# The order of GpSimd's output stores and scatters in a two-layer expert kernel

## The edit

GpSimd's order of work from the fourth block's scatters on is another. Outputs 1 to 4 go out between and behind the scatters of block 3, ahead of the root of block 4; outputs 5 to 10 go out ahead of the scatters of block 4, and outputs 11 to 14 alternate with those. Each engine does the same operations as before; only their order on GpSimd differs.

```diff
             root1(10)
             scatter(3, 0, 2)
             root2(10)
-            scatter(3, 2, 8)
+            scatter(3, 2, 4)
+            store_out(1)
+            scatter(3, 4, 6)
+            store_out(2)
+            scatter(3, 6, 8)
+            store_out(3)
+            store_out(4)
             root_time(4)
-            store_out(1)
-            store_out(2)
-            scatter(4, 0, 1)
-            store_out(3)
-            scatter(4, 1, 4)
-            for w in range(4, 33):
+            for w in range(5, 11):
+                store_out(w)
+            for i in range(4):
+                scatter(4, i, i + 1)
+                store_out(11 + i)
+            for w in range(15, 33):
                 store_out(w)
             gather_y()
             for w in range(33, NW2):
```

## The computation

```python
# layer 0, by sample
h = gelu(einsum('bsh,bhi->bsi', x, Wi[expert]) + bi)
o = einsum('bsi,bih->bsh', h, Wo[expert]) + bo
x = layernorm(o + x) * gamma[expert] + beta[expert]
# layer 1, by token
h = layernorm(x) * ln_g + ln_b
h = (h - mean over time) * rsqrt(var over time + 1e-8)
h = h * gamma_of(subject) + beta_of(subject)
probs = softmax(h @ router_w)
gates, idx = top_k(probs, 2); gates /= gates.sum(-1)
eout_e = relu(h @ exp_w1[e] + exp_b1[e]) @ exp_w2[e] + exp_b2[e]
return x + sum over the two experts of gate * eout
```

## Where the time went without the edit

| | before |
|---|---|
| median of 3 runs | 186.08 us (184.56 to 188.19) |
| profiled execution, time | 184.05 us |
| profiled execution, span | 182.3 us |
| TensorE matmul (PE) busy | 153.8 us, 84% |
| VectorE (DVE) busy | 122.8 us, 67% |
| ScalarE (ACT) busy | 94.4 us, 52% |
| GpSimd (POOL) busy | 111.6 us, 61% |
| output stores, line 603 | 39 times, 963 ns mean, 37.6 us |
| scatters, line 598 | 32 times, 990 ns mean, 31.7 us |
| mean granted TensorE clock | 0.963 of full |

### One profiled run, no edit

One profiled execution on the slowest core, in us unless ns is written; L12 is line 12 of the kernel. 1 busy time (PEld: TensorE's weight loads), 2 busy tenths in 40 slices (PEclk: granted clock), 3 DMA queues, 4 the chain that ended last, 5 costly groups with the idle time before them and its releaser, 6 DMA issues.

```text
span 182.3 us, 5187 instructions
## 1 busy us (share of the span) xinstructions
PE 153.8 (84%) x1306; PEld 147.8 (81%) x1306; DVE 122.8 (67%) x569; ACT 94.4 (52%) x311; POOL 111.6 (61%) x168
## 2 busy tenths in 40 slices
PE   6995799999999989699969999999989999993000
PEld 6785699999999988689959999999879999992000
DVE  5649668778988999779958876654345646554083
ACT  3128625577759429654737465656456565660000
POOL 8971016454886989888587553777777764666000
PEclk9999999999999999999999999999999999999555
DMA  3999954999941187468668475967889874071594
GB/s 67 264 272 327 398 181 120 176 326 359 343 131 33 34 250 237 97 159 210 179 148 228 149 193 178 244 167 220 260 241 258 253 220 131 32 260 46 152 390 165
DMA packets 33949, 36.89 MB, mean 202 GB/s; under 512 B 4104, under 2 KB 23376, under 8 KB 33792
## 3 DMA queue, kind: packets, MB, share of 16 engines
q1 hardware_dynamic: 30528, 30.04, 59.5%
q0 software_dynamic: 2912, 6.44, 10.4%
q10 hardware_dynamic: 480, 0.08, 0.2%
HBM read 28.83 MB, written 7.71 MB: 200 GB/s over the span
## 4 chain that ended last, share of the span: by engine, by line
PE 52%; DMA 13%; SPq 8%; POOL 7%; DVE 7%; issue 5%; ACT 5%; ACTq 1%; DVEq 0%; POOLq 0%
PE bank L1495 15%; PE bank L1510 14%; PE bank L1416 7%; PE bank L1398 6%; DMA pairs<-pair_rows 3%; DMA win_w<-in_L_cond_Wi_dram 3%; SPq L353 3%; POOL pair_rows L598 3%; POOL root L585 3%; DMA pair_rows<-rows,slot 3%; DMA o_all<-o_rows 2%; PE bank L1485 2%; PE bank L1413 2%; ACT hidden L1141 2%; SPq L363 2%
## 5 line engine op out<-in xcount | busy, mean ns | idle before, releaser
L1201 ACT ACTIVATE hidden<-bank,b_c 128x128 f32<-128x128 f32 x156 | 44.3, 369 | 30.8 <-PE bank L1495 30.7
L603 POOL DMA_INDIRECT o_rows<-weighted,dest x39 | 37.6, 963 | 16.5 <-DVE weighted L961 10.0
L1495 PE MATMUL bank<-h_t,win_w 128*128 128x128 f32 x312 | 41.6, 276 | 0.4 <-DVE h_t L939 0.4
L1510 PE MATMUL bank<-w_sb,hidden 128*128 x312 | 41.5, 277 | 0.2 <-issue 0.2
L598 POOL DMA_INDIRECT pair_rows<-rows,slot x32 | 31.7, 990 | 14.7 <-issue 8.6
L1495 PEld LDWEIGHTS bank<-h_t,win_w 128*128 128x128 f32 x312 | 38.0, 192 | 0.7 <-DVE h_t L939 0.6
L1510 PEld LDWEIGHTS bank<-w_sb,hidden 128*128 128x128 f32 x312 | 37.8, 192 | 0.8 <-issue 0.7
L1141 ACT ACTIVATE hidden<-bank,bi_c 128x128 f32<-128x128 f32 x88 | 24.4, 375 | 12.2 <-PE bank L1398 12.2
L958 DVE TENSOR_TENSOR biased<-bank,b_all 128x128 f32<-128x128 f32 x39 | 11.3, 290 | 23.5 <-PE bank L1510 22.7
L1398 PE MATMUL bank<-x_t,win_w 128*128 (+1 forms) x176 | 22.9, 278 | 3.2 <-DVE x_t L735 2.1
L1398 PEld LDWEIGHTS bank<-x_t,win_w 128*128 128x128 f32 x176 | 21.0, 192 | 3.6 <-issue 2.2
(11 more groups left out here) (227 smaller groups left out, 216.9 us busy)
## 6 DMA issues: line engine op xcount, KB each, us to landing
win_w<-in_L_cond_exp_w_dram SPq DMA_DIRECT2D x39, 256.0 KB
win_w<-in_L_cond_Wi_dram SPq DMA_DIRECT2D x22, 256.0 KB
pairs<-pair_rows SPq DMA_DIRECT2D x39, 65.0 KB
wo_sb<-in_L_cond_Wo_dram SPq DMA_DIRECT2D x8, 256.0 KB, 6.2
w_sb<-in_L_cond_exp_w_dram SPq DMA_DIRECT2D x8, 256.0 KB
o_all<-o_rows SPq DMA_DIRECT2D x4, 512.0 KB, 5.5
y_rows<-y SPq DMA_DIRECT2D x11, 128.0 KB
o_all<-in_x_dram SPq DMA_DIRECT2D x4, 256.0 KB, 5.2
```

Of the source, the lines that this page charges most:

```text
L603: pool.indirect_dma_start(o_rows, bass.IndirectOffsetOnAxis(dest[:, w:w + 1], 0), weighted[:, w % OUTS, :], None).then_inc(o_stored[w % OU ...
L1201: A.activation(hidden[:, w % 3, ft * P:(ft + 1) * P], bank[w % 2][:, ft * P:(ft + 1) * P], ACT.Relu, bias=b1_flat[:, bass.ds(bias, FT)][:, ...
L1495: last = mm(bank[w % 2][:, ft * P:(ft + 1) * P], win_w[:, (NW + w) % RING, ft * P:(ft + 1) * P], h_t[:, w % 3, :], start=True, stop=True)
L1510: last = mm(bank[3 + w % 2][:, 0:D], hidden[:, w % 3, ft * P:(ft + 1) * P], w2_sb[:, bass.ds(expert, FF)][:, ft * D:(ft + 1) * D], start=( ...
```

## Timing with the edit

Slower: a run takes 5.3% more time than it did.

The changed kernel is slower: 1.0533 times the time before, with a 95% interval of 1.0451 to 1.0616. The median of ten runs is 197.3 us (193.67 to 203.01) against 185.71 us (184.21 to 189.69). The ratio compares only the faster executions of each kernel, the medians take all ten, and the profiled execution of the changed kernel isn't one of its faster ones. 1.0533 times 185.71 is 195.6 us. The profiled execution took 197.79 us with a span of 196.0, against 184.05 and 182.3.

A forecast was written before the change was run, and what follows sets the result against it. The prediction took a relay as the bound: GpSimd's last scatter, SyncE's load of window 21's pairs, then TensorE. 186.1 plus 8.4 for the late scatter less 0.8 in landing gave 193.6 us, range 190.2 to 196.4.

The forecast's parts named there:

- The relay from scatter to pairs to the end: Block 4's last scatter gates window 21's pairs in SyncE's queue, then window 25's and TensorE; next to no slack.
- The rival: Waits in SyncE's queue hide behind loads made ahead and it catches up; about 187 us, chance 0.06 for within 2%.
- The root's delay: On GpSimd, four stores at about 1.26 us each, less 1.72 us idle, make block 4's root 3.3 to 3.5 us late.
- The sum: Whole kernel: 186.1 us before, plus 8.4 for the late last scatter, less 0.8 in landing; 193.6 us predicted.
- the lateness of the last scatter: On GpSimd, block 4's last scatter starts at about 125.4 us against 116.96, 8.4 us late.
- a gain in landing: In SyncE's less crowded queue the pairs may land half a microsecond to one sooner; 0.8 us taken off.
- about 3 us longer: Film, routing and TensorE behind block 4's root wait this much more; TensorE's own 3 us lie inside the scatter's delay.
- Nothing came back at the end: At the kernel's end GpSimd already keeps up with TensorE, so stores sent early shorten nothing.
- Outputs 5 to 10: Six GpSimd stores ahead of block 4's scatters more than fill the 4.27 us wait for slots, ending at 116.2.

The follow-up runs named there:

- the first trace: Profiled execution of the changed kernel as first measured against the kernel before; that execution took 197.79 us.
- the second trace: The changed kernel run again, unaltered, on the chip of the run with 16 added products: 196.04 us, ratio 1.0512 to the kernel before.

## Review

### Why the prediction was right, with one term missing

**The main cause.** GpSimd's stores of finished outputs, moved ahead, delay two things that TensorE needs next. The root of the last block of tokens, from which the film and then the routing are computed, came 3.3 us late. The last of this block's four scatters, which put its (token, expert) pairs into memory, came 10.6 us late. The pairs of window 21 can be loaded only when that scatter has landed, and SyncE's queue issues the loads behind it in order. The last projection of the loop came 11.7 us late, counted from the first scatter of the block before. Along TensorE these are 2.9 us at the routing, 2.8 of half clock behind it, 4.4 up to the pairs of window 25 (it waited 5.4 us for pairs, against 1.2) and 1.6 of half clock behind that wait.

With only the scatters late the kernel took 193.24 us, and with only the root late 191.76, against 185.13 before on the same chip. By the traces the last projection came 6.4 and 3.9 us late in these two, and 11.7 and 9.7 in two traces of the whole change. The medians are 8.1, 6.6 and, for the whole, 9.5 to 11.6 us over. Whether the two parts simply add up, these few executions don't settle.

**The relay from scatter to pairs to the end held.** The prediction said that there is next to no slack from the last scatter to the end of the loop. In eight traces, in which the last scatter starts 25.8 to 37.1 us behind a fixed point, the load of the pairs of window 25 comes 13.0 to 14.7 us after that scatter, and the last projection follows that load at 33.0 us in seven of them. The rival, that the queue would catch up and the time be about 187 us, didn't come: from the load of pairs 21 to that of pairs 25 the queue took 10.6 us before and 11.7 after, and 10.4 to 11.3 in the six others.

**The root's delay was sized rightly.** Four stores at 1.26 us each, less 1.72 us of idle, should make the root 3.3 to 3.5 us late; it was 3.3. The stores were priced by the distance between starts, 1.26 us, and not by the 0.96 that the profile gives as their duration; by the latter the sum would have been 2.1. That is what the Trainium skill advises, page "Perfetto Trace Analysis", section "GPSIMD Engine Instruction": the durations shown for this engine are unreliable, and one should time by the spacing of starts. This trace agrees with it: stores follow each other at 1.26 us however short their rows are drawn.

**What was missing is the clock.** The sum was "186.1 plus 8.4 less 0.8": the time before, the lateness of the last scatter, and a gain in landing. It had film, routing and TensorE waiting "about 3 us longer" behind the root, and nothing for slower work. TensorE did wait 3.7 us ahead of the routing. But then its granted clock was 0.50 from 113.0 to 119.8 us, and the work from the routing to the up-projection of window 13, 5.8 us before, took 8.5. The values of output 11 came 5.0 us late, where the prediction had about 3. GpSimd, by its new order bound to store output 11 ahead of the second scatter, stood idle 4.0 us for them, and the last scatter was 10.6 us late, not 8.4. A second half-clock stretch, 147.1 to 150.5 us, followed the 2.39 us wait for the pairs of window 25 and made the way from there to the last projection 1.6 us longer.

With 16 needless products in the idle time ahead of the routing the clock stayed full to the end of the loop; none of the later waits for pairs was over 1.85 us there. Then output 11 was 3.3 us late, the last scatter 8.9 and the last projection 7.8, where the prediction's sum has 8.4 for the scatter and 7.6 for the end. That kernel took 193.88 us, 7.4 over the kernel before on its chip: the sum was that of a kernel at full clock. The change itself took 196.04 us on that chip. The Trainium skill, page "TensorE: Matmul & The Clock Gate", section "What's actually happening", says that the array's clock is passed at 1.2 GHz when it has idled and at 2.4 GHz when it is kept busy; the trace agrees, with 0.50 and 1.00 and nothing steady between.

**The size.** The range, 190.2 to 196.4, holds the 195.6 us of the ratio; the median of all ten runs, 197.3, is above it. The centre was 2 us low. In the first trace the last projection came 4.1 us later than the sum has it, and the clock accounts for 3.3 of these: 1.7 through output 11, and 1.6 behind the wait for the pairs of window 25. In the second trace of the same kernel it came 2.1 us later, of which the clock explains 0.6. Of the rest, 1.2 us lie between the last scatter and the load of pairs 25, where the prediction had counted on 0.8 us less than before and 0.4 more came. So the missing clock is shown, but that it makes up the whole 2 us is not.

**Nothing came back at the end, as foretold.** From the start of the last projection to the landing of the last store it was 5.1 us before and after. GpSimd had already kept up with TensorE there.

**Outputs 5 to 10 cost nothing; the turns do.** Six stores stand between the root and the first scatter of the last block. The prediction let them end at 116.2 and this scatter follow at 116.5; it started at 118.35, that is 116.3 on the scale of before. With the four scatters one behind the other and outputs 11 to 14 after them, the last scatter started 6.8 us sooner, and 5.7 us sooner than in the second trace of the change; the kernel took 192.65 us. TensorE then waited for no pairs, only 4.5 us for the film. The end of its work lay within 0.2 us of the kernel in which only the root was late, which had two stores between the root and the first scatter.

### What to carry to other kernels

On an in-order engine that serves several others, put what another engine waits for ahead of what is merely ready: a store whose buffer isn't needed soon is worth no place ahead of a scatter or a root. Before moving a small operation forward, ask whether its own input is late, since everything behind it inherits that wait (here 4.0 us for one output). Where a wait of some microseconds on TensorE is forecast, add a term for the clock. Here the work behind a wait of 2.4 to 4.5 us took 0.9 to 2.7 us longer wherever the clock fell. And before reading a microsecond out of two traces, measure both from a point ahead of the change: identical work ended up to 4.7 us apart here.

### What the runs showed of the hardware that was not expected

An idle stretch of nearly the same length was followed by the half clock or not. In the changed kernel the wait of 2.47 us at 138.61 left the clock at 1.00, and the one of 2.39 us at 146.92 was followed by 0.50 up to 150.5. TensorE's waits in the second trace of the same kernel:

```profile
114.34 1.28 PE L1453 MATMUL bank<-rw_ident,hf 128*128 128x136 f32 x4 [2.69 <-DVE hf L871]
...
137.34 0.33 PE L1491 MATMUL bank<-ident,pairs 128*128 128x128 f32 x1 [3.17 <-DMA pairs<-pair_rows]
...
149.14 0.33 PE L1491 MATMUL bank<-ident,pairs 128*128 128x128 f32 x1 [1.99 <-DMA pairs<-pair_rows]
```

The clock fell at 113.8, before the first of these idle stretches was over, and at 137.7, 0.4 us behind the second; behind the third it stayed full. So the same program loses more or less to the clock from run to run. That this makes its ten times spread over 9.3 us, where those of the kernel before spread over 5.5, is not shown: an execution of 200.42 us had a mean clock of 0.950, and one of 195.33 us had 0.936.

The wait from the last scatter's start to the load that needs it was not constant: 3.8 us before, 2.4 in the changed kernel and 4.3 in its second trace. What makes the difference is not shown.
